# Adding a low-rank delta to a weight by GpSimd's accumulating DMAs in a codebook-quantised linear kernel

### What is the reference?

```python
# x (64, 32, 512); codebook (64,); token (64,) in 0..15; weight (512, 512); lora rank 64; experts (16, 32, 32)
delta      = lora_B @ lora_A * 0.5
cb         = codebook / max(abs(codebook))
thresholds = (cb[:-1] + cb[1:]) * 0.5
wg         = (weight + delta) in groups of 128 columns
normalized = wg / exp(scale_log)
quantized  = cb[searchsorted(thresholds, normalized)]
w          = (quantized - normalized) + normalized
w_eff      = w * scale + delta
x = x + x @ w_eff.T
x = x + einsum('bct,bcd->bdt', x, experts[token])
```

### What was edited?

W is loaded twice, into `wg` and into `fixed`. GpSimd issues DMAs that add delta onto `wg` once and onto `fixed` twice; VectorE's `add_lora` and `make_fixed` are gone. Pair 5 joins the pairs whose low part VectorE makes. For pair 1, ScalarE copies z to `x_sb`, writes minus z_hi into `z_lo`, and a GpSimd DMA adds z onto it, so `less_high` is left out for pairs 1 and 5. One of six warm-up matmuls is dropped. The queue of loads and ScalarE's order are changed with it.

```diff
-WARM_UP = 6
+WARM_UP = 5
-DVE_LOW = (6, 7)
+DVE_LOW = (5, 6, 7)
+DMA_LOW = (1,)
...
             load_x(0)
-            load_w(0)
+            load_w(wg, 0, w_in)
             load_x(1)
+            load_w(fixed, 0, w_again)
             load_x(2)
-            load_w(1)
+            load_w(wg, 1, w_in)
             load_x(3)
...
             load_x(4)
-            load_w(2)
-            load_w(3)
             load_x(5)
+            load_w(fixed, 1, w_again)
             load_x(6)
             load_x(7)
+            load_w(wg, 2, w_in)
+            load_w(fixed, 2, w_again)
+            load_w(wg, 3, w_in)
+            load_w(fixed, 3, w_again)
...
+            def add_delta(dst, u, done):
+                pool.dma_start(dst[:, u], delta[:, u], accum_op=ALU.add).then_inc(done[u], 16)
+            def add_to_wg(u):
+                pool.wait_ge(w_in[u], 16)
+                pool.wait_ge(delta_ready, u + 1)
+                add_delta(wg, u, wg_ready)
+            def add_to_fixed(u):
+                pool.wait_ge(w_again[u], 16)
+                add_delta(fixed, u, fixed_in)
+            def add_again(u):
+                pool.wait_ge(fixed_in[u], 16)
+                add_delta(fixed, u, fixed_in)
+            def add_z(p):
+                pool.wait_ge(z_kept[p], 1)
+                pool.wait_ge(minus_high[p], 1)
+                pool.dma_start(by_group(z_lo, p).bitcast(F32), kept_by_group(p), accum_op=ALU.add
+                               ).then_inc(z_lo_ready[p], 16)
+            add_to_wg(0)
+            add_to_fixed(0)
+            add_again(0)
             pool.wait_ge(levels_counted, 1)
...
+            add_to_wg(1)
+            add_z(1)
+            add_to_fixed(1)
+            add_to_wg(2)
+            add_again(1)
...
-            for p in range(PAIRS):
-                round_z(p)
-                if p >= 1 and p - 1 not in DVE_LOW:
-                    low_z(p - 1)
-                if p == PAIRS - 2:
-                    high_m(0)
+            round_z(0)
+            round_z(1)
+            low_z(0)
+            keep_z(1)
+            round_z(2)
+            minus_z_hi(1)
+            round_z(3)
+            low_z(2)
...
+            round_z(6)
+            high_m(0)
             raise_links(1)
+            round_z(7)
...
             for p in range(PAIRS - 1):
                 make_z(p)
-                if p >= 1 and p - 1 not in DVE_LOW:
+                if p >= 1 and p - 1 not in DVE_LOW + DMA_LOW:
                     less_high(p - 1)
...
-            add_lora(0)
             normalize(0)
...
             for u in range(1, OC):
-                add_lora(u)
                 normalize(u)
                 start_chains(u)
+                if u == 1:
+                    low_z(DVE_LOW[0])
                 low_m(u - 1)
-                make_fixed(u)
                 cut_links(u, 1)
```

More of the change, by code:

```diff
@@ L45 @@
 OUT_BANKS = (1, 6, 7, 2, 3, 4, 5)
-DVE_LOW = (6, 7)
+DVE_LOW = (5, 6, 7)
+DMA_LOW = (1,)
+LOW_DONE = [16 if p in DMA_LOW else 1 for p in range(8)]
 def build(nc, x, tokens, weight, levels, lora, experts, out):
@@ L61, in build @@
         x_sb = sb("x_sb", [P, RT, T])
-        w_sb = sb("w_sb", [P, OC, T])
         lora_sb = sb("lora_sb", [P, T + O])
@@ L133, in build @@
         tok_in = sem("tok_in")
-        w_in = [sem(f"w_in{u}") for u in range(OC)]
         x_in = [sem(f"x_in{i}") for i in range(PAIRS)]
@@ L156, in build @@
         scaled = sem("scaled")
+        w_in = [sem(f"w_in{u}") for u in range(OC)]
+        w_again = [sem(f"w_again{u}") for u in range(OC)]
+        fixed_in = [sem(f"fixed_in{u}") for u in range(OC)]
         wg_ready = [sem(f"wg_ready{u}") for u in range(OC)]
@@ L167, in build @@
         z_hi_ready = [sem(f"z_hi_ready{p}") for p in range(PAIRS)]
+        z_kept = [sem(f"z_kept{p}") for p in range(PAIRS)]
+        minus_high = [sem(f"minus_high{p}") for p in range(PAIRS)]
         z_less_hi = [sem(f"z_less_hi{p}") for p in range(PAIRS)]
@@ L195, in z_rows_in_psum, with by_group, kept_by_group, kept_z @@
             return ps[:, z_banks(p)].rearrange("t s (g n) -> t s g n", g=G)
+        def by_group(zz, p):
+            return zz[:, :, 2 * p * P:2 * (p + 1) * P]
+        def kept_by_group(p):
+            return x_sb[:, 2 * p:2 * p + 2].rearrange("t r n -> t (r n)").rearrange("t (g m) -> t g m", g=G)
+        def kept_z(p):
+            return kept_by_group(p).rearrange("t g (s n) -> t s g n", s=2)
         def out_bank(n):
@@ L215, in load_x, with load_w @@
                 sp.dma_start(x_sb[:, 2 * i:2 * i + 2], x_rows[:, 2 * i:2 * i + 2]).then_inc(x_in[i], 16)
-            def load_w(u):
-                sp.dma_start(w_sb[:, u], weight[u * P:(u + 1) * P]).then_inc(w_in[u], 16)
+            def load_w(dst, u, done):
+                sp.dma_start(dst[:, u], weight[u * P:(u + 1) * P]).then_inc(done[u], 16)
             load_x(0)
-            load_w(0)
+            load_w(wg, 0, w_in)
             load_x(1)
+            load_w(fixed, 0, w_again)
             load_x(2)
-            load_w(1)
+            load_w(wg, 1, w_in)
             load_x(3)
@@ L305, in _ @@
                     pool.sem_inc(fixed_ready, 1)
+            add_to_wg(1)
[3 more added lines that the diff above has]
+            add_again(1)
+            add_to_wg(3)
+            add_to_fixed(2)
+            add_to_fixed(3)
+            add_again(2)
+            add_again(3)
             with pool.If(used_levels > SLOTS + 1):
@@ L341, in _ @@
                 nc.scalar.activation(own_block(q, 0), turned_block(q, 0), ACT.Copy).then_inc(act_blocks_ready, 1)
-            keep_delta(0)
-            for u in range(1, OC):
+            for u in range(OC):
                 keep_delta(u)
@@ L347, in round_z, with keep_z, minus_z_hi @@
                 nc.scalar.activation(pair(z_hi, p), z_rows_in_psum(p), ACT.Copy).then_inc(z_hi_ready[p], 1)
+            def keep_z(p):
+                act.wait_ge(z_ready, p + 1)
+                nc.scalar.activation(kept_z(p), z_rows_in_psum(p), ACT.Copy).then_inc(z_kept[p], 1)
+            def minus_z_hi(p):
+                act.wait_ge(z_hi_ready[p], 1)
+                nc.scalar.activation(by_group(z_lo, p), by_group(z_hi, p).bitcast(F32), ACT.Copy, scale=-1.0
+                                     ).then_inc(minus_high[p], 1)
             def low_z(p):
@@ L353, in _, with raise_links @@
             links = [0]
-            def raise_links(i):
-                for chain in range(CHAINS):
+            def raise_links(i, chains=range(CHAINS)):
+                for chain in chains:
                     s = chain * LINKS + i
@@ L369, in copy_out @@
                 act.wait_ge(out_ready, n + 1)
+                if n // 2 in DMA_LOW:
+                    act.wait_ge(z_lo_ready[n // 2], 16)
                 nc.scalar.activation(out_sb[:, n], out_bank(n), ACT.Copy).then_inc(out_copied, 1)
-            for p in range(PAIRS):
-                round_z(p)
-                if p >= 1 and p - 1 not in DVE_LOW:
-                    low_z(p - 1)
-                if p == PAIRS - 2:
-                    high_m(0)
+            round_z(0)
[6 more added lines that the diff above has]
+            low_z(2)
+            round_z(4)
+            low_z(3)
+            round_z(5)
+            low_z(4)
+            round_z(6)
+            high_m(0)
             raise_links(1)
+            round_z(7)
             raise_links(2)
@@ L425, in make_z @@
                 if p >= Z_SLOTS:
-                    pe.wait_ge(z_lo_ready[p - Z_SLOTS], 1)
+                    if p - Z_SLOTS in DMA_LOW:
+                        pe.wait_ge(z_hi_ready[p - Z_SLOTS], 1)
+                        pe.wait_ge(z_kept[p - Z_SLOTS], 1)
+                    else:
+                        pe.wait_ge(z_lo_ready[p - Z_SLOTS], 1)
                 for r in (2 * p, 2 * p + 1):
@@ L468, in product @@
                     pe.wait_ge(out_copied, n - len(OUT_BANKS) + 1)
+                if n == 1:
+                    pe.wait_ge(z_lo_ready[DVE_LOW[0]], 1)
                 if u == 0 and b == NB - 1:
@@ L474, in product @@
                         pe.wait_ge(z_hi_ready[p], 1)
-                        pe.wait_ge(z_lo_ready[p], 1)
+                        pe.wait_ge(z_lo_ready[p], LOW_DONE[p])
                 add_pass(out_bank(n), m_hi, z_lo, u, columns(n), first=True)
@@ L621, in of_groups @@
                 return scales.rearrange("p (g o) -> p g o", o=1).broadcast_to([P, G, P])
[L623 to L626, removed]
             def normalize(u):
-                dve.wait_ge(wg_ready[u], 1)
+                dve.wait_ge(wg_ready[u], 16)
                 dve.wait_ge(scaled, 1)
@@ L633, in normalize @@
                                 ).then_inc(normed[u], 1)
-            made = {}
-            def make_fixed(u):
-                made[u] = run(V.scalar_tensor_tensor(fixed[:, u], delta[:, u], 2.0, w_sb[:, u], ALU.mult, ALU.add))
             def add_identity(u):
                 own = fixed[:, u, u * P:(u + 1) * P]
-                need(made[u])
```

(11 more changed lines are left out.)

### What did one profiled run look like?

The page is one execution under the profiler, slowest core; times in us unless marked ns, Lnnn a source line. Parts: engine busy times, 40 slices in busy tenths (PEclk is TensorE's granted clock), DMA queues, the critical chain, the costliest instruction groups (busy, mean ns, idle before and its releaser), DMA issues.

```text
span 76.2 us, 1126 instructions
## 1 busy us (share of the span) xinstructions
PE 72.1 (95%) x382; PEld 59.6 (78%) x382; DVE 56.4 (74%) x158; ACT 44.8 (59%) x65; POOL 1.9 (3%) x9
## 2 busy tenths in 40 slices
PE   4999999999999999999899999999999999999950
PEld 4943499999999988888477888788888788888940
DVE  4679999999999999999999989999989430000000
ACT  1997935988888988693057791357990350330420
POOL 4500000000000000000000000000000000000000
PEclk9999999999999999999999999999999999999999
DMA  0789999999100000033303034123033123033142
GB/s 13 190 301 376 393 347 241 367 386 374 44 0 9 0 0 0 0 138 138 138 9 138 0 117 162 41 97 138 0 138 138 44 94 138 10 137 138 57 150 69
DMA packets 6614, 10.03 MB, mean 132 GB/s; under 512 B 1744, under 2 KB 2032, under 8 KB 6608
## 3 DMA queue, kind: packets, MB, share of 16 engines
q1 hardware_dynamic: 6416, 9.90, 37.6%
q10 hardware_dynamic: 192, 0.06, 0.4%
HBM read 5.63 MB, written 4.19 MB: 129 GB/s over the span
## 4 chain that ended last, share of the span: by engine, by line
PE 53%; DVE 41%; issue 1%; ACT 1%; DVEq 0%
PE ps L454 45%; DVE acc L697 6%; DVE kept L668 5%; DVE jump L684 5%; PE ps L406 4%; DVE z_lo L654 3%; PE ps L449 2%; PE ps L496 2%; DVE match L617 2%; DVE norm L631 2%; DVE eff L716 2%; DVE wg L626 2%; DVE fixed L639 2%; DVE turned_pick L577 1%; DVE kept L661 1%
## 5 line engine op out<-in xcount | busy, mean ns | idle before, releaser
L454 PE MATMUL ps<-z_hi,m_lo 128*128 128x512 f32 (+1 forms) x68 | 17.8, 383 | 0.0
L454 PE MATMUL ps<-z_lo,m_hi 128*128 128x512 f32 (+1 forms) x68 | 17.5, 380 | 0.0
L454 PE MATMUL ps<-z_hi,m_hi 128*128 128x512 f32 (+1 forms) x68 | 17.4, 377 | 0.0
L370 ACT ACTIVATE x_sb<-ps 128x512 f32<-128x512 f32 x15 | 8.9, 592 | 12.7 <-PE ps L454 12.7
L431 PEld LDWEIGHTS ps<-blocks,x_sb 128*128 128x128 f32 x128 | 15.4, 192 | 1.0 <-issue 0.5
L431 PE MATMUL ps<-blocks,x_sb 128*128 128x128 f32 x128 | 15.6, 275 | 0.0
L454 PEld LDWEIGHTS ps<-z_lo,m_hi 128*128 128x128 f32 x68 | 12.1, 188 | 2.8 <-ACT m_hi L365 0.6
L454 PEld LDWEIGHTS ps<-z_hi,m_hi 128*128 128x128 f32 x68 | 12.4, 188 | 2.4
L454 PEld LDWEIGHTS ps<-z_hi,m_lo 128*128 128x128 f32 x68 | 12.1, 189 | 2.4 <-DVE m_lo L648 0.3
L360 ACT ACTIVATE raised<-kept,top_step 128x512 f32<-128x512 f32 x18 | 12.2, 719 | 2.4 <-DVE kept L668 2.4
L668 DVE SCALAR_TENSOR_TENSOR kept<-norm,top,raised 128x512 f32<-128x512 f32 x18 | 12.7, 747 | 0.7 <-ACT raised L360 0.7
(11 more groups left out here) (79 smaller groups left out, 57.0 us busy)
## 6 DMA issues: line engine op xcount, KB each, us to landing
x_sb<-in_x SPq DMA_DIRECT2D x8, 512.0 KB, 7.0
out<-x_sb SPq DMA_DIRECT2D x15, 256.0 KB, 2.5
w_sb<-in_weight SPq DMA_DIRECT2D x4, 256.0 KB, 6.1
lora_sb<-in_lora SPq DMA_DIRECT2D x1, 256.0 KB, 3.6
out<-x_sb SPq DMA_DIRECT2D x2, 128.0 KB, 1.9
blocks<-turned_pick SPq DMA_DIRECT2D x4, 32.0 KB, 5.3
halves<-in_experts SPq DMA_DIRECT2D x1, 64.0 KB, 1.9
levels_sb<-in_levels ACTq DMA_DIRECT2D x1, 40.0 KB, 2.2
```

Of the source, the lines that this page charges most:

```text
L370: nc.scalar.activation(out_sb[:, n], out_bank(n), ACT.Copy).then_inc(out_copied, 1)
L454: made = nc.tensor.matmul(dst, mm[:, u, g * P:(g + 1) * P], zz[:, g, n_cols], start=first and g == 0, stop=last and g == G - 1)
```

### What were the times without the change?

| | before |
|---|---|
| median of 3 runs | 77.79 us (77.66 to 78.11) |
| the profiled execution: time, span | 77.97 us, 76.2 us |
| TensorE (PE) busy | 72.1 us (95%) |
| VectorE (DVE) busy | 56.4 us (74%) |
| ScalarE (ACT) busy | 44.8 us (59%) |
| GpSimd (POOL) busy | 1.9 us (3%) |
| granted TensorE clock | 1.00 |
| first copy of delta out of PSUM begins (ScalarE) | 7.76 us |
| `normalize(0)` on VectorE begins | 13.76 us |
| busy share of the DMA engines, 10 to 19 us | 0.97 to 1.40 in each microsecond |
| DMA traffic, 9 to 11 us and 14 to 19 us | 371 to 401 GB/s |

### Did it help?

The kernel now needs 6.2% more time.

| | before | after |
|---|---|---|
| median | 77.82 us (77.66 to 78.11) | 82.66 us (82.12 to 83.19) |
| ratio, 95% interval | | 1.0617 (1.0537 to 1.0696) |
| profiled execution: time, span | 77.97, 76.2 us | 82.12, 80.3 us |
| z stage on TensorE begins | 9.43 us | 9.36 us |
| `normalize(0)` on VectorE begins | 13.76 us | 15.62 us |

The change made the kernel 6% slower. All of the loss is there by the second turn; behind it the kernel after is 0.6 us shorter. The ratios leave out the slower of two states that executions fall into; this concerns one run of the kernel before, and two of experiment 5, one of them its profiled one.

What follows compares the result with a forecast made beforehand. TensorE was taken to bound the kernel. Two `less_high` (1.1 us) and one warm-up (about 0.3) give 1.4 us; a DMA stall of 0.3 to 0.5 leaves about 1.0: 76.8 us, range 75.9 to 78.8.

Steps and rivals of the forecast that it cites:

- the additions priced as loads: Additions and W, at some 380 GB/s, delay x4 to x7 at least 2.6 us; TensorE stalls 0.3 to 0.5 us.
- The rival: wg's addition in tile 0 lands 2.5 us late, first turn slips 0.5 us, about 78.3 us; slower by over 0.5%: 0.22.
- One warm-up matmul less: At TensorE's start, one warm-up of six is worth 0.49 us, about 0.3 counted since delta products may await their load.
- VectorE level with TensorE up to the first turn, and tile 0 shorter by 1.2 us: VectorE's chain runs level with TensorE's; it loses 0.61 us for wg, 0.60 for fixed, up to 1.6 with the pick.
- VectorE level with TensorE in tile 1: VectorE loses 1.2 us and gains a 1.13 us subtraction of z, so most of the 1.4 us reaches the end.
- Two `less_high` fewer, 1.1 us: TensorE loses two `less_high`, each 0.55 us from its start to the next matmul's, so 1.1 us.

Runs made afterwards that it cites:

- experiment 5: The changed kernel with GpSimd issuing the addition of z for pair 1 before the second addition to fixed of tile 0: 83.32 us, ratio 1.0715.

### Why was the prediction wrong?

**Main cause.** An adding DMA keeps the DMA engines busy about twice as long as a copy of the same bytes. The 13 additions (3.67 MB) took 21.3 us of all 16 engines, 172 GB/s; as plain copies, with the same queues, order and waits, 10.3 us, 355 GB/s. With the copies the kernel took 77.95 us, as the kernel before did; with the additions 82.66. So 4.7 of the 4.8 us lost hang on the adding. It worked through three delays: wg of tile 0 was usable at 15.62 us (VectorE had begun `normalize(0)` at 13.76 us before), so the first turn waited 1.38 us; z of pair 1 landed 9.7 us after its issue and the first product waited 2.04 us; and behind that wait TensorE's granted clock read 0.62 and 0.52 in the two stretches from 30 to 34 us, near its lower level of 1.2 GHz, which cost 1.56 us more for two passes.

**The step that failed: the additions priced as loads.** The prediction put the additions to tile 0 at some 380 GB/s, the rate of the loads, and so at 2.6 us of delay for the later loads of x and a stall of 0.3 to 0.5 us. The measured rate of the additions was 172 GB/s. It also looked for the harm at the loads of x. What set the time was the landing of the additions themselves: in the trace of the changed kernel the two long waits of TensorE, 1.38 and 2.04 us, named no load of x. Stalls at x do occur: with pair 1 put back on TensorE and ScalarE, TensorE waited 0.86 us for a load of x, but the first turn then waited another 0.90 us for VectorE, so this stall did not set the time.

**The addition of z for pair 1 was left out of the sum.** The prediction booked the `less_high` that it saves and not its landing. With pair 1 put back on TensorE and ScalarE alone, the kernel took 80.15 us, 2.5 us less. With the weight's additions put back on VectorE instead, the addition of z landed 6.2 us after its issue, at 24.1 us, and nobody waited. It is late only in company. Nor does issuing it earlier help: with it ahead of the second addition to fixed the kernel took 83.32 us, no less than 82.66. In the one execution traced, of 84.14 us, it was issued at 17.54 us in place of 20.77, and VectorE waited 3.97 us for fixed.

**The rival: wg of tile 0 lands after 7.0 us, the first turn slips, 78.3 us.** Its mechanism came true: issued at 8.73 us and used at 15.62, 6.9 us later. The first turn came 1.0 us after that of before, where 0.5 was forecast. But the rival stopped there and missed the addition of z and the clock, so its time was 4.4 us short as well. The Trainium skill, page "DMA: Bandwidth & Descriptors", section "Anatomy of one DMA — SWDGE (gpsimd) path", fits 2.0 us plus bytes over 436 GB/s for a DMA of GpSimd, an estimate of 2.6 us for 256 KB. The trace does not agree for these additions in loaded queues: 3.3 us at the least, 6.8 at the median, 10.2 at the most; the same DMAs as copies took 2.3, 3.7 and 8.1 us.

**One warm-up matmul less, counted as 0.3 us.** Not settled. VectorE's transpose of the pick began 0.24 us earlier (5.49 for 5.73 us), the z stage on TensorE only 0.07 us (9.36 for 9.43 us). But in the six traced variants of the changed kernel, whose start is the same, the z stage began at 8.36 to 9.11 us, 0.3 to 1.1 us earlier than in the kernel before. With one trace of each kernel, single executions scatter by more than the term.

**VectorE level with TensorE up to the first turn, and tile 0 shorter by 1.2 us.** VectorE was ahead, by some 0.9 us: before, the first turn began 1.38 us after VectorE had begun eff (25.62 for 24.24 us), after, where the turn waited for it, 0.50 us (26.61 for 26.11). The work on tile 0 did get shorter, but wg came 1.9 us later than VectorE had begun with it before, and the identity's addition now stands behind the eight steps, where it waited 0.36 us for fixed. Without the adding, `normalize(0)` still began at 14.83 us, for 13.76 before: a copy queued among the loads ate most of that saving, and the first product still waited 0.38 us for z. That is part of why even copies bring the kernel only to par.

**VectorE level with TensorE in tile 1.** True only as long as the DMAs carry the weight and land in time: with plain copies neither m_lo nor eff of tile 1 kept TensorE waiting. With the weight back on VectorE the subtraction of pair 5 was too much: TensorE waited 0.96 us for m_lo and 0.51 us for eff, 78.62 us; with pair 5 back on TensorE and ScalarE too, 77.51 us.

**Two `less_high` fewer, 1.1 us.** Mis-sized too. From the start of the z stage to the first turn TensorE took 16.19 us before. With the weight back on VectorE and both `less_high` gone, it took 15.71 us, 0.5 us less. With one of the two gone, 16.07 us, 0.1 us less. The prediction put ScalarE's extra pass for pair 1 at nothing; in the first of these two kernels TensorE's weight loads for pair 5 began at 19.27 us after idling 0.40 us, just after ScalarE had read out pair 2 (19.16 us), for which pair 5 must wait by the kernel's order. That explains some 0.2 us; where the rest of the saving went is open. So little of this half of the change can be kept: with pair 1 by DMA addition, ScalarE's order for it, one warm-up matmul less and the identity added later, the kernel took 77.51 us for 77.87 before, 0.3% less, at the edge of what the runs resolve (0.9969, interval 0.9938 to 0.9999).

**What stays open.** Whether the engines lose their time to the adding itself or to the doubled number of packets (2256 for 1104) was not separated. One rival can be set aside for the stretch where z of pair 1 was late: that VectorE keeps GpSimd from issuing. The Trainium skill, page "SBUF — State Buffer", section "SBUF: two separate sides", says that some VectorE instructions lock GpSimd out of writing its descriptors, while the DMA engines stand idle. Here the engines were full, at a DMA share of 1.19 to 1.22 from 26 to 30 us, with nearly nothing but the additions in the queues; so what bounds the additions there is not that.

### What carries over to other kernels?

Price a DMA that adds by the time it takes of the engines, here twice that of a copy, and look for its landing, not only for what it delays: each one that an engine waits for needs its own line in the sum. Offload by DMA where the DMA engines are about to fall idle (here after 20 us) and the result has slack, as the addition for pair 1 alone, which nobody waited for; thirteen of them behind full load queues turned saved engine work into waits. Count the passes that the offload adds elsewhere, here one of ScalarE. Where TensorE waits long, add what the lower clock costs behind the wait, here 1.56 us behind a wait of 2.04.

### What was not expected of the hardware?

- An addition from SBUF onto SBUF took 21.3 us of the 16 DMA engines for 3.67 MB, a copy 10.3 us, and the number of packets doubled (2256 for 1104). Alone in its queue one addition of 512 KB took 6.2 us from issue to landing, and 3.6 us of all 16 engines (4.7% of a span of 76.8 us), so it is slow without company too.
- In the stretches where additions ran nearly alone, the DMA share read 1.19 to 1.22 at 204 to 205 GB/s; a stretch of loads read 1.06 at 409 GB/s. A full share says nothing of the rate.
- GpSimd spent 0.86 us at the least on the issue of an addition of 256 KB, and 0.54 us on most issues of a copy.
